# Where beta is added, where y is split, and how the gate weights are laid out, in a four-layer kernel

## The diff under test

Four things are done. (1) Beta is added to x3b in device memory, by eight accumulating DMAs early in each half, and the norm only loads x3b. (2) y of the last eight tiles is split by ScalarE and VectorE in the mixing part and stored in two parts; the second half loads both parts directly, in pieces of 512 columns. (3) The gate's high and low weights lie side by side, so that one product with 16 columns replaces two with 8; the two sums are added by a product with two stacked identities. (4) The x3 tiles 11 to 15 take other slots, and their reloads move to other steps, to make room for the high part of y.

```diff
-X3_AT = [2, 3, 5, 6, 0, 1, 13, 7, 8, 2, 3, 5, 6, 0, 1, 13]
+X3_AT = [2, 3, 5, 6, 0, 1, 13, 7, 8, 2, 3, 6, 5, 0, 8, 6]
+X3_BEFORE = {9: 0, 10: 1, 11: 3, 12: 2, 13: 4, 14: 8, 15: 11}
+X3_STEP = {1: (9, 10), 2: (11, 12), 3: (13,), 5: (14,), 6: (15,)}
...
+    names["y3h"] = [at("l2_y3h_0", slot(1), [P, D], F32R), at("l2_y3h_1", slot(13), [P, D], F32R)]
...
# layer 2, gpsimd
-                    pool.wait_ge(y3_made, 2 * (t + 1))
-                    pool.dma_start(SC["y3"][t - NT // 2], y3[t % 2][:]).then_inc(y3_stored[t % 2], 16)
+                    n = t - NT // 2
+                    pool.wait_ge(y3_hi, t + 1)
+                    pool.dma_start(SC["y3"][0][:, :, n * P:(n + 1) * P],
+                                   y3h[t % 2][:].bitcast(F32).rearrange("p (k j) -> p k j", k=KC)).then_inc(y3_stored[t % 2], 16)
+                    pool.wait_ge(y3_lo, n + 1)
+                    pool.dma_start(SC["y3"][1][:, :, n * P:(n + 1) * P],
+                                   y3[t % 2][:].rearrange("p (k j) -> p k j", k=KC)).then_inc(y3_stored[t % 2], 16)
# layer 2, scalar
+                act.wait_ge(y3_made, 2 * (t + 1))
                 if t < NT // 2:
-                    act.wait_ge(y3_made, 2 * (t + 1))
+                    if t == NT // 2 - 1:
+                        act.wait_ge(x3b_stored[1], 16 * 2)
+                        act.wait_ge(x3b_stored[2], 16 * 2)
                     cols = slice(t * P, (t + 1) * P)
                     act.copy(y[0][:, :, cols], y_raw[:, :, cols]).then_inc(y3_hi, 1)
+                else:
+                    if t >= NT // 2 + 2:
+                        act.wait_ge(y3_stored[t % 2], 32 * ((t - NT // 2) // 2))
+                    act.copy(y3h[t % 2][:], y3[t % 2][:]).then_inc(y3_hi, 1)
# layer 2, vector: y3_low, now called for all tiles
+            if t >= NT // 2:
+                dve.tensor_tensor(y3[t % 2][:], y3[t % 2][:], y3h[t % 2][:].bitcast(F32), ALU.subtract).then_inc(y3_lo, 1)
+                return
# layer 3, gpsimd
-                for t in range(4):
-                    cols = n * HALF + t * P
-                    pool.dma_start(y_raw[:, :, cols:cols + P], SC["y3"][4 * n + t].rearrange("p (k j) -> p k j", k=KC)).then_inc(y_loaded[n], 16)
-
-        def add_beta(T):
-            pool.wait_ge(x3b_loaded[T % 2], 16 * (T // 2 + 1))
-            pool.dma_start(x3b[:, T % 2, :], A["L3_ffn_ln_beta"].partition_broadcast(P), accum_op=ALU.add).then_inc(beta_added[T % 2], 16)
+                for part in range(2):
+                    cols = slice(n * HALF, (n + 1) * HALF)
+                    pool.dma_start(y[part][:, :, cols], SC["y3"][part][:, :, cols]).then_inc(y_loaded[n], 16)
+
+        def add_beta(half):
+            for sem in x3b_stored:
+                pool.wait_ge(sem, 16 * NT // 4)
+            for T in range(HT * half, HT * (half + 1)):
+                pool.dma_start(tile_of(SC["x3b"], T), A["L3_ffn_ln_beta"].partition_broadcast(P), accum_op=ALU.add).then_inc(beta_added[half], 16)
...
             if end:
-                add_beta(HT * (half - 1))
-                add_beta(HT * (half - 1) + 1)
                 for t in range(HT):
                     T = HT * (half - 1) + t
-                    if front:
-                        pool.wait_ge(y_hi, t + 1)
-                        pool.tensor_tensor(y_chunk(y[1], t), y_chunk(y_raw, t), y_chunk(y[0], t).bitcast(F32),
-                                           ALU.subtract).then_inc(y_ready[t // 4], 1)
                     pool.wait_ge(out_made, T + 1)
                     pool.dma_start(tile_of(out, T), acc[:, t, :]).then_inc(out_stored, 16)
-                    if t + 2 < HT:
-                        add_beta(T + 2)
...
+            if first:
+                add_beta(half)
# layer 3, scalar (in norm)
-                if half == 0:
-                    act.wait_ge(y_loaded[T // 4], 64)
-                    act.copy(y_chunk(y[0], T), y_chunk(y_raw, T)).then_inc(y_hi, 1)
# layer 3, vector (in finish)
-            dve.wait_ge(beta_added[T % 2], 16 * (T // 2 + 1))
+            dve.wait_ge(x3b_loaded[T % 2], 16 * (T // 2 + 1))
# layer 3, tensor
             def gate_block(n):
-                pe.wait_ge(y_ready[n], 4 * (half + 1))
+                y_there(pe, n, half)
                 for k in range(KC):
-                    last = split_product(pe, pd[n][0][0:EG, :], [w[:, k, :] for w in gate],
-                                         [v[:, k, n * HALF:(n + 1) * HALF] for v in y], k == 0, k == KC - 1)
+                    cols = slice(n * HALF, (n + 1) * HALF)
+                    if k:
+                        pe.matmul(pd[n][0][0:EG, :], gate[:, k, 0, :], y[1][:, k, cols], start=False, stop=False)
+                    last = pe.matmul(pd[n][0][0:2 * EG, :], gate[:, k, :, :].rearrange("p v e -> p (v e)"), y[0][:, k, cols],
+                                     start=k == 0, stop=k == KC - 1)
+                    if k == 0:
+                        pe.matmul(pd[n][0][0:EG, :], gate[:, k, 0, :], y[1][:, k, cols], start=False, stop=False)
                 last.then_inc(g_mm, 1)
...
-                    last = pe.transpose(pd[0][1][:, t * EG:(t + 1) * EG], gT[:, t * P:(t + 1) * P], K["ident"][0:EG, 0:EG])
+                    last = pe.matmul(pd[0][1][:, t * EG:(t + 1) * EG], gT[:, t * P:(t + 1) * P], K["gate"][0:2 * EG, 0, :],
+                                     start=True, stop=True)
...
-    SC["y3"] = nc.dram_tensor("scratch_y3", (NT // 2, P, D), F32).ap()
+    SC["y3"] = [nc.dram_tensor(f"scratch_y3_{part}", (P, KC, NT // 2 * P), F32).ap() for part in ("hi", "lo")]
```

More of the change, by code:

```diff
@@ L1150, in phase_l2 @@
         "B B_raw y2s y2 war blank lg below every pos expert_of ids G Gd res brow brow_raw bias_tmp val taken pick").split()]
-    half_tmp, rT, eo, x3, d, mats, bias3, y3, y, y_raw, ea, tr, po = [buf[n] for n in (
-        "half_tmp rT eo x3 d mats bias3 y3 y y_raw ea tr po").split()]
+    half_tmp, rT, eo, x3, d, mats, bias3, y3, y3h, y, y_raw, ea, tr, po = [buf[n] for n in (
+        "half_tmp rT eo x3 d mats bias3 y3 y3h y y_raw ea tr po").split()]
     ge, key, lg2, ex, posf, steps, count, steps_int, pair_int, compare, prod = [buf[n] for n in (
@@ L1172, in phase_l2 @@
         "l2_bias_lo ones_cut gate_hi gate_lo pair_ids route_step exp_done rank_mm pairs_stored l2_B_top l2_B_half l2_B_rest")
-    (row_ids, twice, tr_mm, r_hi, r_lo, eo_mm, eo_act, eo_dve, mats_zeroed, d_first, x3_made, y_mm, y3_made, y3_hi) = s_.sems(
+    (row_ids, twice, tr_mm, r_hi, r_lo, eo_mm, eo_act, eo_dve, mats_zeroed, d_first, x3_made, y_mm, y3_made, y3_hi, y3_lo) = s_.sems(
         "row_ids pair_twice pair_turned rT_hi rT_lo expert_mm expert_out_act expert_out_dve mats3_zeroed delta_first x3_made y3_mm y3_made "
-        "y3_hi")
+        "y3_hi y3_lo")
     def chunk(c):
@@ L1248, in x3_again @@
         def x3_again(t):
-            old = t - 9
+            old = X3_BEFORE[t]
             sp.wait_ge(x3b_stored[old % 4], 16 * (old // 4 + 1))
@@ L1348, in sync @@
                 y2_in(9 + s, 1)
[L1349 to L1352, removed]
+            for t in X3_STEP.get(s, ()):
+                x3_again(t)
         sp.wait_ge(base_mm, 2 * NT)
@@ L1434, in scalar @@
         act.wait_ge(K["l2_loaded"], 16)
-        act.copy(K["gate_s"][0][:], K["gate"][:]).then_inc(gate_hi, 1)
+        act.copy(K["gate_s"][:, :, 0, :], K["gate"][:]).then_inc(gate_hi, 1)
         act.copy(K["ones_r"][:], K["ones"][:]).then_inc(ones_cut, 1)
@@ L1637, in y3_out @@
             if t >= NT // 2 + 2:
-                dve.wait_ge(y3_stored[t % 2], 16 * ((t - NT // 2) // 2))
+                dve.wait_ge(y3_stored[t % 2], 32 * ((t - NT // 2) // 2))
             elif t == NT // 2:
@@ L1652, in y3_low @@
             dve.wait_ge(y3_hi, t + 1)
+            if t >= NT // 2:
+                dve.tensor_tensor(y3[t % 2][:], y3[t % 2][:], y3h[t % 2][:].bitcast(F32), ALU.subtract).then_inc(y3_lo, 1)
+                return
             dve.tensor_tensor(y[1][:, :, cols], y_raw[:, :, cols], y[0][:, :, cols].bitcast(F32), ALU.subtract).then_inc(y_ready[t // 4], 1)
         dve.wait_ge(gate_hi, 1)
-        dve.tensor_tensor(K["gate_s"][1][:], K["gate"][:], K["gate_s"][0][:].bitcast(F32), ALU.subtract).then_inc(gate_lo, 1)
+        dve.tensor_tensor(K["gate_s"][:, :, 1, :], K["gate"][:], K["gate_s"][:, :, 0, :].bitcast(F32), ALU.subtract).then_inc(gate_lo, 1)
         dve.wait_ge(gate_lo, 1)
+        dve.tensor_tensor(K["gate"][0:2 * EG, 0, :], K["ident"][0:2 * EG, 0:EG], K["ident"][0:2 * EG, EG:2 * EG], ALU.add).then_inc(gate_lo, 1)
+        dve.wait_ge(gate_lo, 2)
         prior["conv_out"](dve, NT - 2)
@@ L1707, in vector @@
             for t in mixed_tiles(s):
-                if t < NT // 2:
-                    y3_low(t)
+                y3_low(t)
         first["up_lo"](dve, 0)
@@ L1862, in phase_l3 @@
         "y_ready y3_stored x3b_stored x3p_made y3_made").split()]
-    gT = scratch[0:EG, :]
+    gT = scratch[0:2 * EG, :]
```

(32 more changed lines are left out.)

## The computation

```python
def _L3_ffn_ref(hidden_states, gate_w, up_w, down_w, fc1_w, fc2_w, expert_w, ln_gamma, ln_beta):
    # HID, INT, LAT, NE, K = 1024, 2048, 512, 8, 2
    logits = hidden_states @ gate_w                        # 8 experts
    routing_weights, _ = top_k(logits, K)
    h = relu(hidden_states @ up_w) ** 2
    shared_out = h @ down_w
    expert_out = (hidden_states @ fc1_w) @ expert_w
    routed_out = (expert_out * sum(routing_weights, -1)) @ fc2_w
    return _layernorm(shared_out + routed_out, ln_gamma, ln_beta)
...
x = x + _L2_ffn_ref(...)                  # the kernel's x3
y = _L3_cond_ref(x, ...)                  # per batch item: a 64 x 64 mixing matrix, plus a bias ("x3b" keeps x, "y3" is y)
x = x + _L3_ffn_ref(y, ...)               # = normalised * gamma + beta + x
```

## Baseline

| | |
|---|---|
| time, median of 3 (lowest to highest) | 1732.76 us (1729.97 to 1732.8) |
| profiled execution: own time / span | 1743.05 us / 1741.3 us |
| TensorE busy | 1610.1 us (92%) |
| VectorE, ScalarE, GpSimd busy | 830.0, 506.7, 327.4 us |
| mean granted TensorE clock | 0.967 |
| DMA | 230.18 MB, mean 132 GB/s |
| share of the chain of waits: `pu`, `pd` products | 25%, 22% |
| share of the chain: beta into `l_x3b`, x3b into `l_x3b` | 3%, 2% |

### One profiled run, no edit

How to read it: one execution, slowest core, us unless ns; L and a number is a source line. 1 busy time by engine, 2 the same in 40 slices (tenths; PEclk the granted TensorE clock), 3 DMA queues, 4 the chain that set the end, 5 groups by cost and what they waited for, 6 DMA issues and landing times.

```text
span 1741.3 us, 20651 instructions
## 1 busy us (share of the span) xinstructions
PE 1610.1 (92%) x7768; PEld 1300.5 (75%) x7768; DVE 830.0 (48%) x1307; ACT 506.7 (29%) x761; POOL 327.4 (19%) x266
## 2 busy tenths in 40 slices
PE   6799778999999879999999999999599999999993
PEld 3688635888987547887888888887468888888873
DVE  5355437898456455853333333332823333333344
ACT  2343213333327441202222222212232222222121
POOL 2000011123407451011111111113521111111111
PEclk9899879999999999999999999999899999999997
DMA  8477663465675675883211111116821111111146
GB/s 285 113 173 170 169 105 97 133 201 183 207 262 162 218 261 203 317 298 130 85 49 49 48 48 48 49 49 180 227 77 49 49 49 48 48 48 49 49 121 181
DMA packets 113113, 230.18 MB, mean 132 GB/s; under 512 B 22439, under 2 KB 61471, under 8 KB 111650
## 3 DMA queue, kind: packets, MB, share of 16 engines
q1 hardware_dynamic: 81322, 154.19, 28.1%
q0 software_dynamic: 18880, 59.85, 11.7%
q10 hardware_dynamic: 12832, 15.08, 3.0%
HBM read 160.31 MB, written 76.61 MB: 136 GB/s over the span
## 4 chain that ended last, share of the span: by engine, by line
PE 74%; DMA 7%; DVE 3%; issue 1%; ACT 1%; POOL 0%; ACTq 0%; DVEq 0%; POOLq 0%
PE pu L1845 25%; PE pd L1845 22%; PE l_po L1845 10%; PE pf L1845 6%; DMA l_x3b<-in_L_ffn_ln_beta 3%; DMA l_x3b<-scratch_x3b 2%; PE pw L392 2%; PE pw L391 2%; PE l_ea L1221 2%; PE l_ea L1778 1%; DMA scratch_expert_out<-expert_out,pair_ids 1%; DMA scratch_g<-latent_out 1%; PE l_po L1778 1%; PE pg L998 1%; PE l_ea L1793 1%
## 5 line engine op out<-in xcount | busy, mean ns | idle before, releaser
L1845 PE MATMUL pd<-down_hi,hid_hi 128*128 128x512 f32 x640 | 250.7, 392 | 10.4 <-DVE acc L2091 7.5
L1845 PE MATMUL pd<-down_hi,hid_lo 128*128 128x512 f32 x640 | 250.0, 391 | 0.0
L1845 PE MATMUL pd<-down_lo,hid_hi 128*128 128x512 f32 x640 | 249.9, 391 | 0.0
L1845 PE MATMUL pu<-y_hi,up_hi 128*128 128x512 f32 x640 | 249.2, 389 | 0.0
L1845 PE MATMUL pu<-y_hi,up_lo 128*128 128x512 f32 x640 | 249.0, 389 | 0.0
L1845 PE MATMUL pu<-y_lo,up_hi 128*128 128x512 f32 x640 | 249.0, 389 | 0.0
L2156 DVE TENSOR_TENSOR hid_lo<-hidden,hid_hi 128x512 fp32r<-128x512 f32 x64 | 44.3, 692 | 396.7 <-ACT hid_hi L2064 396.7
L1987 POOL TENSOR_TENSOR down_lo<-raw,down_hi 128x1024 fp32r<-128x1024 f32 x40 | 100.4, 2509 | 699.7 <-ACT down_hi L2000 699.7
L2058 ACT ACTIVATE hidden<-pu 128x512 f32<-128x512 f32 x64 | 38.3, 598 | 465.0 <-PE pu L1845 465.0
L2095 DVE TENSOR_TENSOR acc<-pd,acc 128x512 f32<-128x512 f32 x224 | 143.5, 686 | 54.7 <-PE pd L1845 51.4
L1845 PEld LDWEIGHTS pd<-down_hi,hid_hi 128*128 128x128 f32 x640 | 120.7, 189 | 37.4 <-DVE acc L2091 8.8
(11 more groups left out here) (314 smaller groups left out, 2564.1 us busy)
## 6 DMA issues: line engine op xcount, KB each, us to landing
X<-scratch_x SPq DMA_DIRECT2D x256, 64.0 KB, 2.7
l_x<-scratch_x SPq DMA_DIRECT2D x32, 512.0 KB, 6.5
delta<-scratch_expert_out SPq DMA_DIRECT2D x32, 512.0 KB, 6.3
raw<-in_up SPq DMA_DIRECT2D x32, 512.0 KB, 3.7
raw<-in_down SPq DMA_DIRECT2D x32, 512.0 KB, 4.3
x_in<-in_x SPq DMA_DIRECT2D x16, 512.0 KB, 4.9
scratch_x<-x_in SPq DMA_DIRECT2D x16, 512.0 KB, 4.8
scratch_x<-l_x SPq DMA_DIRECT2D x16, 512.0 KB, 5.4
```

Source lines behind the costliest of these rows:

```text
L1845: mm = pe.matmul(out, lhs[a], rhs[b], start=first and n == 0, stop=last and n == len(pairs) - 1)
```

## A guess before measuring

It took TensorE to bound the up and down products, but not the two normalisations, where the change acts. From 1732.8 us it took 27 (middle), 13 (end) and 3 (opening), and added 3 (costs): 1693 us, range 1684 to 1708.

## Timing with the edit

Run time went down by 1.6%.

| | before | after |
|---|---|---|
| time, median of 4 (lowest to highest) | 1731.37 us (1728.92 to 1732.8) | 1703.29 us (1698.99 to 1704.15) |
| ratio, 95% interval | | 0.9837 (0.9816 to 0.9857) |
| profiled execution: own time / span | 1743.05 / 1741.3 us | 1703.07 / 1701.3 us |
| TensorE busy | 1610.1 us (92%) | 1595.2 us (94%) |
| mean granted TensorE clock | 0.967 | 0.979 |

The change is 28.1 us faster (25 to 32 by the interval). The two traces differ by 40.0 us, since the profiled execution of before was 12 us longer than its timed median and that of after was not. So the traces are compared stage by stage. The marks are the first base product of tile 7, the first gate product, the last up product of the first half, the first up product of the second half, the last up product, and the end.

What follows compares the result with a forecast made beforehand.

Steps and rivals of the forecast that it cites:

- Middle: Between the halves, 80.8 us: with only the x3b load left VectorE follows TensorE, gate blocks shrink; 52 to 54 us, gain 27.
- End: From the last down products at 1670.9: about 5 us follow the eight tiles, output issued at 1720 instead of 1733, gain 13.
- Opening: Two gate blocks lose 8 products each: gain of 3.6 us, of which about 1 may go elsewhere.
- later split of the first up weights: In the opening, behind the new splitting of y: may take back about 1 us of the 3.6 gained.
- Mixing part: Second-half y stored in two parts, 4 MB more each way, DMA engines already 0.98 busy: deltas may come 1 to 3 us late.
- The sum: Whole kernel: 1732.8 - 27 - 13 - 3 + 3 = 1693 us.
- The strongest way to the other side: Late mixing steps starved 6 us each and y load cancelling beta's middle gain: about 1740 us; chance of slower 0.04.
- The background additions: The 16 beta additions in device memory have two idle-DMA stages to hide in; no size given.

## Review

### Why the prediction was right in its direction and mechanism, and 10 us too hopeful

The main cause of the measured gain is that beta's addition left the norms. The stages named here are those of the traces: the middle runs from the last up product of the first half of the tokens to the first up product of the second, the end from the last up product on, the front up to the base product of tile 7. Before, each norm ran a serial chain, load x3b, add beta by DMA, write the tile, then load again; it held the middle at 80.8 us for 54 us of TensorE work, and put the last output 13 us later than without it. With that move alone on the kernel before, the middle took 63.0 us, the end 59.4, and the kernel 1708.1 us against 1734.6. With everything but that move it took 1749.5 us. So the rest of the change costs time by itself (9 to 20 us by its interval), and only gains about 3 us by stages once beta is out of the way (1050.2 against 1053.0 us after the front); the timed runs do not tell that last difference apart.

**Middle, forecast 27 us gained: 26.1.** The step said that VectorE would follow TensorE once only the x3b load was left. It did: VectorE was busy for 32.0 of 46 us, TensorE for 44.1, and no DMA is in the chain. (The step's 7.01 us for "x3b load and beta addition" is the addition alone; the load before it took 3.88.) Moving beta alone gave 17.8 us of it; the gate's paired weights (one product of 16 columns in place of two of 8) gave 5.6, as measured by undoing them; that leaves 2.7 for y arriving split. By the traces these 2.7 are 1.6 us by which the gate products started earlier, and 1.1 us by which they were shorter (48 of them in 12.81 us instead of 13.92). The first is a thing the prediction did not see: VectorE's norm operations were held up by GpSimd's subtractions. In the middle before, and then after, by line (busy us, mean ns of one, idle time before):

```profile
L2105 DVE SCALAR_TENSOR_TENSOR scratch<-acc,l_neg_mean,gamma 128x1024 f32<-128x1024 f32 x8 | 18.8, 2350 | 0.9 <-DVE l_neg_mean L2141 0.2
```

```profile
L2112 DVE SCALAR_TENSOR_TENSOR scratch<-acc,l_neg_mean,gamma 128x1024 f32<-128x1024 f32 x8 | 10.3, 1284 | 0.7
```

The 2350 ns are a mean of two kinds: five of the eight took 1.28 us, as all do after, and three took 4.05 to 4.26 us, each with a GpSimd subtraction of 2.6 to 2.7 us starting 0.3 to 0.5 us into it. With beta moved alone, the subtractions still there, one of the eight was long (3.30 us, mean 1536 ns), and one operation at the end of the chain took 3.19 us instead of 1.28, which put the gate products off. The Trainium skill, page "SBUF — State Buffer", section "SBUF: two separate sides", says that a VectorE operation with two SBUF inputs and a GpSimd operation that reads SBUF shut each other out of a shared port pair for a whole instruction. This trace agrees: the long ones are longer by 2.8 to 3.0 us, about a whole subtraction.

**End, forecast 13 us: 13.3.** The step put about 5 us of addition, mean, square, root and output behind the last down product. By the trace it is 5.7: eight tiles of products, 43.5 us from 1644.20, and the output's issue at 1693.49.

**Opening, forecast 3.6 for shorter gate products less 1 for a later split of the first up weights: 1.5, and 1.3 given back in the second half.** This term was mis-sized. In the first half the three separate gate products, put back, cost 2.1 us, and the stage was then 0.6 us longer than before, about what the 1 us allowed for. Adding the two gate sums needs eight small float32 products, 16 instructions in the trace (1.88 us), in place of eight transposes (0.59 us), on TensorE's path in each half; the prediction left them out.

**Mixing part, forecast 1 to 3 us lost (3 in the sum): 6.4. This is the step that failed.** It rightly named the deltas (the expert outputs loaded for each mix) as what would come late, and gave them too small a price. Over the last three steps the DMA engines went from 0.83 busy to full, and the slowest of the last deltas took 13.3 us to land where it had taken 9.7. TensorE stood idle for 4.4 us, and its next 16 products ran at a lower clock, 3.75 us instead of 1.79; the prediction had no term for the second. The second-half y was now stored in a high and a low part. Leaving the low part unstored brought the stage from 141.0 back to 134.5 us, with the high part still in 512-byte pieces; storing both parts as whole 4 KB rows brought it to 136.5. So the second store in short pieces is the cause: the same 4 MB more in long pieces cost 1.9 us and not 6.4. The prediction counted only the bytes.

**The sum, forecast 1693 us: 1703.3.** The stages after the front differ by 33.2 us, where the forecast had 40: 3.4 more lost in mixing than the 3 allowed, 2.8 less gained on the gate outside the middle (0.2 instead of 3), 0.6 in the other two. The remaining 5 us, between 33.2 by stages and 28.1 by the timed runs, is not explained. The stage lengths of before come from an execution that was 12 us longer than its median (granted clock 0.967; timed runs of the same kernel later had 0.969 to 0.976), and the prediction subtracted savings read from that trace from the median. The front, whose products the change leaves alone, varied from 648.1 to 658.0 us among the seven traces, and the median of the kernel before was 1734.6 and 1735.0 us in two later sets of runs, 3.2 and 3.6 us above this one; that the 5 us lie in either was not shown.

**The strongest way to the other side** was that starved mixing steps (6 us each) and a late y load would cancel the gain. Only the last step was starved, and TensorE did not wait for the y load.

The background additions themselves cost nothing that the trace shows. During those of the first half DMA was 0.45 busy instead of 0.17 and TensorE had no gap.

### What to carry to other kernels

Where a tile goes through load, a small DMA operation, compute and the next load in series, moving the small operation to data that rests in device memory takes its latency out of the chain; find it by the chain of waits alternating between two DMAs while TensorE idles. Extra stores put into a stage whose DMA engines are above 0.8 busy should be priced by what the stage's last load waits for, and stored in long pieces where the layout allows, even if the load later has to be in short ones: here that took 4.5 us off one stage of the trace, though the timed medians (1700.1 against 1703.3 us) do not tell the two kernels apart. A change in several parts is worth undoing part by part: here one part carried nearly all, and the others alone made the kernel slower. A timed total that comes out as expected needs its stages looked at too: without the store of the low part it did, while three other stages had given back most of what mixing gained.

### What the runs showed of the hardware

- Same bytes, other piece size: with stores of 512 bytes the last three mixing steps had 373 GB/s and a largest delta landing of 13.3 us; with 4 KB it was 375 GB/s and 11.6 us, and GpSimd's issue of a store took 0.53 us instead of 0.84 to 1.07. The Trainium skill, page "DMA: Bandwidth & Descriptors", section "Specifications", gives 512 bytes or more as the size for line rate. The rates of this case agree; the landing times behind a full queue still differed.
- A beta addition behind 8 MB of y on the same queue took 24.8 us to land, behind 4 MB 15.6 us, and 5 to 8 us in the chain of waits at the end of the kernel before, with neither.
- Right after the small products that turn the gate result (16 instructions, 1.88 us), TensorE's granted clock was below full in the kernel with the low part unstored, though TensorE had been busy through the 8 us before and stayed busy. In the second half:

```profile
1242.00:1250.00 8.00, 8.00 (x44) 6.57 (x43) 0.00 (x0) 2.39 (x5) 0.00 (x0) 1.00 0.00 0
1250.00:1256.00 6.00, 6.00 (x20) 4.77 (x21) 4.11 (x12) 1.92 (x3) 2.45 (x1) 0.72 0.33 96
```

The 96 up products behind the turn took 23.62 us there and 21.98 in the full change, which is the 1.6 us more in its second half; the kernel that stored whole rows showed 23.60 us. The first half of both kernels shows the same: 48 up products behind the turn in 12.7 us instead of 11.1, at a mean granted clock of 0.79 over 8 us. With transposes in the same place the 96 took 21.98. The 0.72 is a mean over 6 us of full clock, 2.4 GHz, and the lower level, 1.2 GHz. Why the same products brought it in both halves of two kernels, and in neither half of the full change or of the kernel with beta back in the norms, was not tried.
